# State-space stage: the correction of the step sizes' logarithm on GpSimd and ScalarE instead of VectorE

**Profile.** How to read it: one execution, slowest core, us unless ns; L and a number is a source line. 1 busy time by engine, 2 the same in 40 slices (tenths; PEclk the granted TensorE clock), 3 DMA queues, 4 the chain that set the end, 5 groups by cost and what they waited for, 6 DMA issues and landing times. The chain is left out here.

```text
span 2499.5 us, 31915 instructions
## 1 busy us (share of the span) xinstructions
PE 2221.2 (89%) x8668; PEld 1345.7 (54%) x8669; DVE 1427.2 (57%) x2086; ACT 952.5 (38%) x1747; POOL 1308.6 (52%) x1094
## 2 busy tenths in 40 slices
PE   6999999999657798989889888977769999999998
PEld 3555666666333545555555546464534555666665
DVE  5212222222189999999999999999435122222222
ACT  3111221222355665657576666655223111212221
POOL 1631444444157868686778777786203703444443
PEclk9999999999869799999899999998889999999999
DMA  5323222222211101111110101111033322222222
GB/s 197 105 104 105 44 44 46 43 45 44 61 43 35 51 31 50 41 47 44 44 43 31 60 31 51 31 51 30 22 125 109 127 82 47 44 46 43 46 44 34
DMA packets 94343, 144.77 MB, mean 58 GB/s; under 512 B 13808, under 2 KB 69808, under 8 KB 91792
## 3 DMA queue, kind: packets, MB, share of 16 engines
q1 hardware_dynamic: 62800, 105.87, 12.8%
q0 software_dynamic: 31424, 37.53, 9.2%
HBM read 102.70 MB, written 40.65 MB: 57 GB/s over the span
## 5 line engine op out<-in xcount | busy, mean ns | idle before, releaser
L1027 POOL TENSOR_TENSOR b_dB<-b_dtz,b_Bn 128x512 f32<-128x512 f32 x512 | 654.7, 1283 | 295.3 <-DVE b_h L1425 246.3
L1425 DVE TENSOR_TENSOR_SCAN b_h<-b_dA,b_state,b_dB 128x512 f32<-128x512 f32 x512 | 647.4, 1269 | 10.6 <-ACT b_dA L1168 3.4
L1211 PE MATMUL b_pH<-const,b_h 128*128 128x128 f32 x2048 | 334.8, 291 | 186.3 <-DVE b_acc L1435 152.9
L1168 ACT ACTIVATE b_dA<-b_dt,b_negA 128x512 f32<-128x512 f32 x512 | 352.1, 688 | 337.3 <-DVE b_h L1425 331.8
L1211 PEld LDWEIGHTS b_pH<-const,b_h 128*128 128x128 f32 x2048 | 248.9, 148 | 374.0 <-issue 153.1
L1435 DVE SCALAR_TENSOR_TENSOR b_acc<-b_pH,b_C,b_acc 128x512 f32<-128x512 f32 x480 | 348.9, 727 | 16.1 <-PE b_pH L1211 13.2
L320 POOL DMA_INDIRECT x<-a_ys,a_slot_ids x71 | 112.5, 1584 | 153.5 <-DVE a_ys L692 142.0
L320 POOL DMA_INDIRECT out<-c_ys,c_slot_ids x71 | 112.3, 1582 | 153.6 <-DVE c_ys L692 142.0
L661 DVE TENSOR_TENSOR c_hs<-c_sg,c_pU 128x512 f32<-128x512 f32 x71 | 48.8, 687 | 237.9 <-PE c_pU L455 237.9
L661 DVE TENSOR_TENSOR a_hs<-a_sg,a_pU 128x512 f32<-128x512 f32 x71 | 48.8, 687 | 236.8 <-PE a_pU L455 236.8
L312 POOL DMA_INDIRECT c_xs<-normed_c,c_slot_ids x71 | 69.3, 977 | 155.3 <-PE c_pX L446 154.1
(11 more groups left out here) (302 smaller groups left out, 3552.3 us busy)
## 6 DMA issues: line engine op xcount, KB each, us to landing
b_Bn<-b_rows SPq DMA_DIRECT2D x128, 256.0 KB, 3.3
Wa<-moe SPq DMA_DIRECT2D x9, 1536.0 KB, 7.6
Wc<-moe SPq DMA_DIRECT2D x9, 1536.0 KB, 7.4
a_x_all<-x SPq DMA_DIRECT2D x8, 512.0 KB, 8.5
normed_a<-a_xnb SPq DMA_DIRECT2D x8, 512.0 KB, 2.9
x<-a_ys SPq DMA_DIRECT2D x16, 256.0 KB, 2.1
b_xf<-x SPq DMA_DIRECT2D x8, 512.0 KB, 4.8
b_xb<-x SPq DMA_DIRECT2D x8, 512.0 KB, 3.9
```

The lines of the kernel that those rows point to most:

```text
L1027: g.tensor_tensor(dB[:, u % B_BUFS, :], dtz[:, q, k, :], Bn[:, n % 2, :], ALU.mult).then_inc(s_dB, 1)
L1168: a.activation(dA[u % A_BANKS][:, :], dt[:, q, k, :], ACT.Exp, scale=negA[:, k * N + n:k * N + n + 1]).then_inc(s_dA, 1)
L1211: last = t_.transpose(bank[:, i * P:(i + 1) * P], part, ident)
L1425: v_.tensor_tensor_scan(h[:, n % H_BUFS, k, :], dA[u % A_BANKS][:, :], dB[:, u % B_BUFS, :], initial=state[:, n, k:k + 1], op0=ALU.mult, o ...
```

**Starting point.**

| what | before |
|---|---|
| median of 3 runs | 2502.74 us (2502.51 to 2503.71) |
| the profiled execution's own time | 2501.29 us |
| its span in the trace | 2499.5 us |
| VectorE busy, whole span | 1427.2 us (57%) |
| GpSimd busy, whole span | 1308.6 us (52%) |
| ScalarE busy, whole span | 952.5 us (38%) |
| TensorE busy, whole span | 2221.2 us (89%) |

**Reference program.**

```python
dt = softplus(einsum('bld,ed->ble', z, dt_w) + dt_b)
dA = exp(dt[..., None] * A)
dBz = (dt * z)[..., None] * Bm[:, :, None, :]
h = scan of h = dA * h + dBz along the 4096 tokens   # 16 states for each of 512 channels
y = einsum('bldn,bln->bld', h, Cm) + z * Dp
```

**Patch.** In the kernel before, VectorE computes eo = (eo - 1) - a from eo = 1 + a, and GpSimd does dt = dt + el and then dt = dt - eo, with el = ln(1 + a). Now ScalarE computes 1 + a and subtracts 1 again, and GpSimd does el = el + a, el = el - eo, and dt = dt + el. The first of the three sums stands one slot earlier. ScalarE's logarithm of a block now waits for the block before to have its `dt` (it waited for that block's first sum), and two waits ahead of |v| are others.

```diff
-    "dt_ln": (44, 49, 53, 57), "dt_low": (44, 49, 53, 57), "dt_sum": (45, 50, 54, 58), "dtz": (46, 51, 55, 59),
+    "dt_ln": (43, 48, 52, 56), "dt_low": (44, 49, 53, 57), "dt_sum": (45, 50, 54, 58), "dtz": (46, 51, 55, 59),
...
 def softplus(eng, g, u, c, q):
                 if u == AT["dt_ln"][b]:
                     eng.wait_ge(s_el, n)
-                    g.tensor_tensor(dt[:, q, b, :], dt[:, q, b, :], el[:, :], ALU.add).then_inc(s_log, 1)
+                    g.tensor_tensor(el[:, :], el[:, :], ea[:, :], ALU.add).then_inc(s_log, 1)
+                if u == AT["dt_low"][b]:
+                    eng.wait_ge(s_log, n)
+                    eng.wait_ge(s_eo, 2 * n)
+                    g.tensor_tensor(el[:, :], el[:, :], eo[:, :], ALU.subtract).then_inc(s_gain, 1)
                 if u == AT["dt_sum"][b]:
-                    eng.wait_ge(s_log, n)
                     eng.wait_ge(s_gain, n)
-                    g.tensor_tensor(dt[:, q, b, :], dt[:, q, b, :], eo[:, :], ALU.subtract).then_inc(s_dt, 1)
+                    eng.wait_ge(s_relu, n)
+                    g.tensor_tensor(dt[:, q, b, :], dt[:, q, b, :], el[:, :], ALU.add).then_inc(s_dt, 1)
...
 ScalarE, front:
-                        wait(act, s_gain, n)
+                        wait(act, s_log, n)
+                        wait(act, s_eo, 2 * n)
                         a.activation(ea[:, :], pF[bank][:, :], ACT.Abs, bias=w["dt_b"][:, b:b + 1]).then_inc(s_ea0, 1)
...
-                        wait(act, s_log, n)
+                        wait(act, s_gain, n)
+                        a.activation(eo[:, :], ea[:, :], ACT.Copy, bias=1.0).then_inc(s_eo, 1)
+                        wait(act, s_dt, n)
                         a.activation(el[:, :], ea[:, :], ACT.Ln, bias=1.0).then_inc(s_el, 1)
-                        wait(act, s_dt, n)
-                        a.activation(eo[:, :], ea[:, :], ACT.Copy, bias=1.0).then_inc(s_eo, 1)
+                        act.wait_ge(s_eo, 2 * n + 1)
+                        a.activation(eo[:, :], eo[:, :], ACT.Copy, bias=-1.0).then_inc(s_eo, 1)
...
 VectorE, front:
-                for b in range(EB):
-                    if u == AT["dt_low"][b]:
-
-                        dve.wait_ge(s_eo, c * EB + b + 1)
-                        v_.scalar_tensor_tensor(eo[:, :], eo[:, :], 1.0, ea[:, :], op0=ALU.subtract, op1=ALU.subtract).then_inc(s_gain, 1)
```

**Effect.** The kernel now needs 0.93% less time.

The changed kernel takes 2478.32 us (median; 2476.26 to 2480.50), the kernel before 2502.74 us; the ratio is 0.9907, with a 95% interval from 0.9896 to 0.9918. It is 24.4 us faster.

The account below looks back on a forecast made before the run. VectorE was taken to bound the kernel, busy 882.16 of 900.00 us. The window's 3.2 us gain less 0.6 us for ScalarE gave 2.6 us x 7 chunks = 18 us, so 2485 us, range 2477 to 2501.

Parts of the forecast that it names:

- VectorE bounds the stage: Between 760 and 1660 us VectorE bounds the kernel, busy 882.16 of 900.00 us, mostly with the scan and the weighing.
- the operation's own 31.3 us bound the gain: In the loop, 28 operations of 1116 ns leave VectorE; their 31.3 us bound the gain.
- the operation is slow because it meets GpSimd: In the loop, the removed VectorE operations take 1116 ns each because they collide with GpSimd.
- GpSimd as the new slower engine: In the 38.60 us window, VectorE would need 34.1 us and GpSimd, with four more additions of 1.25 us, 39.6 us.
- the lead of three products hiding it: GpSimd starts each product three scans ahead, so about 4.2 us of lag in the window cost nothing.
- 39.6 - 4.2 = 35.4 us: New length of the 38.60 us window: GpSimd's time less its free lag, 3.2 us less than before.
- ScalarE's wait for GpSimd's lagging sums: ScalarE's logarithm waits for the block before's finished sum, and the next decay stands behind it: 0.6 us lost a chunk.
- its two terms: GpSimd's window time, 34.64 + 4 x 1.25 = 39.6 us, and the lag that costs nothing, about 4.2 us.
- Seven fronts alike: Each of seven chunks was to gain the same 2.6 us, 18 us in all.
- The front that runs alone came out even: The first front, where VectorE does the sums itself, keeps three sums a block and should be about even.
- the way to the other side: ScalarE's wait makes the lead unusable: the window takes 39.6 us, 1 us more, ending near 2511 us; slower had chance 0.11.

**Why the prediction was right in direction and short in size.**

A front is the making of a chunk's step sizes and gates. The first chunk's front runs alone, ahead of the loop; seven others run beside the scans of the chunk before. Slots are the 64 scans of a chunk, and the step sizes are made in the dense stretch from slot 43 to slot 60.

**The main cause.** The change is faster because it takes an operation off VectorE, which is the engine that sets the pace wherever step sizes are made beside the scans. With the changed order kept, and one operation of the same kind and shape put back on VectorE that nobody waits for, the kernel took 2501.5 us, within 0.1% of the kernel before (2501.9 us beside it); without it, 2478.3 us. So the other reading, that the gain comes from handing results over between fewer engines, does not explain it.

**That VectorE bounds the stage, and that the operation's own 31.3 us bound the gain.** The first is right: with the operation removed and nothing put in its place, the kernel took 2461.9 us, 39.9 us less than before. The second is wrong: 39.9 us came back, not 31.3. The operation held up VectorE's next instructions by 29.2 us; later slots of the same fronts lost some 9 us more, about half of it in waits of VectorE for TensorE that this run doesn't have; and the front that runs alone, which has one step less in VectorE's own chain in that run, ended 2.9 us earlier.

**That the operation is slow because it meets GpSimd.** The trace before bears this out. In the front that runs alone, where GpSimd is idle, it takes 691 ns; beside GpSimd up to 1784 ns, and a GpSimd product of 1.27 us beside it takes 1.7 to 1.8 us. Timeline of the kernel before:

```profile
699.71 0.69 DVE L1397 SCALAR_TENSOR_TENSOR b_eo<-b_eo,b_ea 128x512 f32<-128x512 f32 x1 [1.04 <-ACT b_eo L1112]
...
819.05 1.26 POOL L927 TENSOR_TENSOR b_dt<-b_dt,b_el 128x512 f32<-128x512 f32 x1
819.08 1.78 DVE L1397 SCALAR_TENSOR_TENSOR b_eo<-b_eo,b_ea 128x512 f32<-128x512 f32 x1
...
820.27 1.71 POOL L1027 TENSOR_TENSOR b_dB<-b_dtz,b_Bn 128x512 f32<-128x512 f32 x1
```

The scan, one of whose two inputs lies in PSUM, takes 1249 to 1284 ns throughout. The Trainium skill, GPSIMD Engine Reference, section Specifications, says that GpSimd's access to SBUF is shared with VectorE and that operations with two SBUF inputs contend. The trace agrees: 691 against 1784 ns with both inputs in SBUF. No run here takes the collision away and leaves the operation, so how much of the gain is collision and how much plain time was not separated.

**GpSimd as the new slower engine, with the lead of three products hiding it.** The mechanism was right. GpSimd makes each scan's input three slots ahead, and the prediction let it fall behind by that lead at no cost. In the stretch that took 38.60 us before, GpSimd is now busy in all of 34.72 us; the lead lasts until slot 62, whose product is ready 0.12 us before its scan, and in the first front and three of the six others the scan of slot 63 waits for GpSimd. With one product less of lead the kernel took 2486.9 us, 8.6 us more, and it is the scan of slot 62 that comes where that of slot 63 came, 41.4 to 41.5 us behind slot 43.

**The size: the step that failed.** The prediction subtracted: the stretch falls from 38.60 us to GpSimd's 39.6 - 4.2 = 35.4 us, 3.2 us less, and ScalarE's wait for GpSimd's lagging sums takes 0.6 us back, 2.6 us a front. The six fronts beside a feed-forward gained 3.9 us each. GpSimd's bound was not what was off, though it falls behind the stretch and not in it: it puts the scan of slot 63 at 41.4 us behind slot 43, and without the three slots from 60 to 63 (5.5 us) and the 0.64 us ahead of the stretch that is 35.3 us. (That is in part luck: its two terms were each about 1 us too small, and this cancels. 33 operations 1.23 us apart are 40.6 us and not 39.6, so the lag that cost nothing was some 5.3 us and not 4.2.) What was mis-sized is the gain in the stretch. The 38.60 us were read in one front, and one of the three shorter ones; over the six, the stretch averaged 39.0 us before and 35.0 us after, a gain of 4.0 us instead of 3.2 (GpSimd's delay falls behind it). In the three longer ones before (39.2 to 39.8 us) the granted TensorE clock was 0.93 over the front and VectorE waited 1.1 to 1.2 us for TensorE, against 0.96 and 0.4 to 0.6 us in the others; the prediction had no term for TensorE. The 0.6 us was mis-sized too: the slots behind the stretch took only 0.15 us a front more than before, and with two buffers for the logarithm, so that ScalarE need not wait there, the kernel took 2480.0 us and gained nothing.

**Seven fronts alike.** The front that runs alone came out even, as forecast (the first scan starts at 708.0 us in both kernels). That the seven others gain alike was wrong, the other way: the first of them gained 0.5 us, not 2.6. GpSimd's row, its operations without a gap from slot 43 on, sets its length (43.2 us from slot 43 to slot 0 of the next chunk; 43.3 to 44.4 us in five of the others), but the first front, which has no feed-forward in its slots, took only 43.7 us before, and the others 46.8 us and more. There the case that the prediction put as the way to the other side, that ScalarE's wait ties the decays (the scans' other input) to GpSimd's lag, came true in part: ScalarE waits 1.74 and 1.75 us for lagging sums, the decays stand behind them, and scans start 1.36 and 2.31 us late. But the wait itself is not the price: with the two buffers for the logarithm the first front takes 43.24 us against 43.22. GpSimd's pace is the price. With VectorE's operation gone and only one more GpSimd sum a block, the first front takes 43.20 us.

**What the moved work gives back.** Some 15 us of the 38.4 us of slot time that the operation's removal alone frees: with one more GpSimd sum a block the kernel took 2472.1 us, 10.2 us more than with nothing moved, and with one more ScalarE copy instead 2466.1 us, 4.2 us more. Forecast were 7 x 2.6 = 18 us, and 0.5 + 6 x 3.9 = 24 us came. That the total came within 7 us of the 2485 us forecast is in part luck: the first front fell short by 2.1 us, and the six others together gained 7.6 us more than forecast.

**What to carry to other kernels.**

Move work off the engine that sets the pace even to a slower engine, but add up the new engine's instructions slot by slot in the dense stretch, not over the stage: GpSimd was busy 52% of the span before and 54% after, and yet has no idle time left in the stretch that matters. What it may fall behind there is its lead in buffers, and the iteration can't be shorter than the new engine's row less that lead; an iteration that was short already (here the first) gains least. Read the stretch in several iterations before subtracting from it: here it took 38.0 to 39.8 us. An operation on the pacing engine can cost more than the distance to its next instruction (38.4 against 29.2 us here), so removing it alone, on the chip, tells more than its busy time.

**What the runs showed of the hardware.**

- A VectorE operation with both inputs in SBUF can lose all of its overlap with GpSimd: the operation put back took 670 ns at best and 2.82 us at worst, there beside two GpSimd operations of 1.29 and 1.30 us that kept their own time. In other places it was the GpSimd operation that grew, from 1.27 to 1.71 us or 1.84 us. The worst case, timeline of that run:

```profile
1343.82 1.29 POOL L1034 TENSOR_TENSOR b_dB<-b_dtz,b_Bn 128x512 f32<-128x512 f32 x1
1344.08 2.82 DVE L1406 SCALAR_TENSOR_TENSOR b_spare<-b_spare 128x512 f32<-128x512 f32 x1
1345.05 1.30 POOL L937 TENSOR_TENSOR b_dt<-b_dt,b_el 128x512 f32<-128x512 f32 x1
```

- The same sum of 128x512 in f32 took 692 ns on VectorE (in the front that runs alone) and 1268 ns on GpSimd. The Trainium skill, GPSIMD Engine Reference, section Engine selection, puts such work on VectorE, with GpSimd about twice as slow for two inputs. The trace agrees with the ratio (1268 / 692 = 1.8); the time of the kernel went the other way, because in the dense stretch VectorE had no time left (busy 38.29 of 38.60 us) and GpSimd had (34.64 us, and its lead).
- Between slot 43 and the next chunk's slot 0 VectorE's weighing waited for TensorE only where the granted TensorE clock was below 1.00 over these slots: in the eight traces none of the 28 fronts beside a feed-forward at 1.00 has such a wait (of more than 0.05 us), and 18 of the 20 at 0.93 to 0.97 have one.
